# Gates as a table in DRAM, gathered for each slot; slot 0's rows, the token products and the split of expert 1 moved

## The chip, the cores and the metric

The kernel runs on one core of one Trainium2 chip. The metric is the device time of one execution in microseconds (us). The core's engines are TensorE (PE; its weight loads are PEld), VectorE (DVE), ScalarE (ACT), GpSimd (POOL) and SyncE (SP), which mostly starts DMA transfers. Each runs its own list of instructions in order and waits for the others through semaphores.

## The reference

The input `x` has 2 x 1024 tokens of 256 features. A conditioning network makes a row `c` for each token, and a mixture of experts runs on it; `x` plus its result is the output.

```python
cat = jnp.concatenate([w[0] * h, w[1] * t, w[2] * m, w[3] * n, w[4] * r, w[5] * s], axis=-1)
c = _mlp_ln(cat, int_W1, int_b1, int_W2, int_b2, int_g, int_be)
logits = jnp.einsum('bth,eh->bte', c, router_w) + router_b
topv, topi = jax.lax.top_k(logits, 2)
gates = jax.nn.softmax(topv, axis=-1)
for e in range(8):
    w = jnp.sum(gates * (topi == e), axis=-1)
    h = silu(c @ gate_w[e].T) * (c @ up_w[e].T)
    acc = acc + (h @ down_w[e].T) * w[..., None]
x = x + acc
```

`h` and `t` are layer norms of `x` with gains looked up per token, `s` likewise, and `m`, `n`, `r` add a small network's output.

## The kernel before

The work has two halves. In the first, eight **groups** of 256 tokens pass through the conditioning network. Group `g`'s result is normalised (`norm_c`), split into a float16 high and low part (`c_high`, `back_low`), and stored as rows of `c_rows` in DRAM by SP (`store_c`, 256 KB). The router's logits are taken one group later, ranked on DVE (`rank`).

In the second half each **slot** is 128 tokens of one expert. With these inputs the experts have 5, 10, 3, 1, 3, 5, 1 and 7 slots, 35 in all. POOL gathers a slot's 128 rows from `c_rows` (`gather_slot`, one indirect DMA), PE turns them (`flip_rows`), ACT and DVE split them (`rows_full`, `rows_out`), PE does the gate and up products in four quarters (`gate_up`, L1609, 24 products each), ACT the SiLU, DVE the product and split of the hidden part (`product`, `low_part`), PE the down products (`down`, L1627), ACT scales the result by the tokens' gates (`gated`), and POOL adds it to the output in DRAM (`scatter`, an indirect DMA). The rows of slot s+1 are turned in slot s, before its last quarter.

Every product is made of float16 parts, so each expert's weights are split into `w_hi` (ACT, `split_high`) and `w_lo` (DVE, `split_low`) out of `staged`, a float32 buffer for one expert that SP fills in two halves (`load_half`, 1.5 MB each; a half waits until its four old pieces are split). An expert is eight pieces. The plan of how many pieces are done by the end of each slot is computed on DVE into `ctl` (`slot_pieces`): two a slot, at most four experts ahead (`most`), at least the next slot's expert (`least`).

Slots 0 to 3 (`EARLY`) need only the first ten tiles of tokens: they hold tokens of expert 0, found by a counting product in group 7 (`early_counts`, `early_places`, `early_slots`), which uses `iota_rep`, a counter spread in two halves by ACT (`spread_iota`). While they run, DVE works out all other slots' places (`tile_places` to `slot_columns`); PE then finds, by 32 one-hot products, the token of each place (`slot_tokens`, 44 columns, L1640, in slot 3) and the gate of each place in two float16 parts (`slot_gates`, 88 columns, L1646, behind slot 3). The results of slots 0 to 3 are kept unscaled until the gates are there. POOL's part of the hand-over reads:

```python
gather_slot(EARLY + 1)
scatter(0, first=True)
gathered(EARLY + 1)
scatter(1)
gather_slot(EARLY + 2)
scatter(2)
gathered(EARLY + 2)
scatter(3)
with pool.Fori(EARLY, ahead) as s:
    gather_slot(s + 3)
    scatter(s)
    gathered(s + 3)
```

`gathered(s)` waits for the rows and tells PE. A scatter waits until the one before has landed.

## Time and profile before

| | us |
|---|---|
| median of three runs | 477.82 (474.9, 477.82, 480.63) |
| profiled execution | 477.75 |
| its span | 475.6 |
| PE busy | 419.7 (88%) |
| DVE busy | 304.9 (64%) |
| ACT busy | 256.6 (54%) |
| POOL busy | 216.3 (45%) |

The span runs from the first to the last instruction; the 2.15 us to the profiled execution's own time lie around it. Busy shares are means over very different stages, so they only say which engine to look at first. A wait in brackets behind a row names the time that the engine stood still before it and what ended that.

### The profile page before, as it was taken

Reading aid. Unit: us, or ns where it says so; the run is one execution under the profiler, and the core shown is the slowest. Engines: PE = TensorE matmul, PEld = TensorE weight load, DVE = VectorE, ACT = ScalarE, POOL = GpSimd, SP = SyncE. Lnnn points to the kernel's source line nnn. Section 1 sums busy time; section 2 is a strip of 40 time slices with the busy share of each in tenths; the row PEclk is TensorE's granted clock in tenths of the full one; section 3 lists DMA queues with packets and bytes.
Section 4 is the critical chain, followed back from the end, with each engine's and each line's share of the span. In section 5 each row is a group of like instructions: output and inputs, shape, how many; then the busy total and the mean of one; then the engine's idle time right before and its main releaser. Section 6 shows DMA issues by size and latency. Waiting matters only on the chain.

```text
span 475.6 us, 15589 instructions
## 1 busy us (share of the span) xinstructions
PE 419.7 (88%) x5115; PEld 381.1 (80%) x5116; DVE 304.9 (64%) x774; ACT 256.6 (54%) x565; POOL 216.3 (45%) x280
## 2 busy tenths in 40 slices
PE   2888899998779999597999999998999996999990
PEld 2356687777659898597999999997999996999980
DVE  2688888888636983654676766666767676344440
ACT  2633555555444543554676766666666775354540
POOL 6776755555344101546353544534545353234231
PEclk9999999999978998998999999999999999899996
DMA  7997262100116131243554355255345432111221
GB/s 233 362 337 290 68 232 67 44 22 23 33 57 236 55 108 39 35 156 53 156 166 95 103 165 157 46 153 165 48 140 168 94 102 33 18 26 33 33 33 11
DMA packets 18032, 52.26 MB, mean 110 GB/s; under 512 B 2822, under 2 KB 11398, under 8 KB 15916
## 3 DMA queue, kind: packets, MB, share of 16 engines
q1 hardware_dynamic: 9964, 38.49, 23.5%
q0 software_dynamic: 8048, 13.51, 14.9%
q8 instruction: 12, 0.20, 0.2%
q14 instruction: 8, 0.07, 0.0%
HBM read 45.30 MB, written 8.91 MB: 114 GB/s over the span
## 4 chain that ended last, share of the span: by engine, by line
PE 58%; DVE 14%; issue 9%; POOL 6%; DMA 6%; ACT 3%; DVEq 1%; SPq 1%; ACTq 0%; POOLq 0%
PE bank L1609 35%; PE bank L1627 16%; DMA out<-area_n,idx_now 3%; DMA w_lo<-in_mlp_rows 2%; DVE area_n L999 2%; POOL rstd L443 2%; PE bank L1583 2%; PE bank L1549 1%; PE bank L1646 1%; ACT area_n L673 1%; DVE w_lo L1072 1%; DVE w_hi L1034 1%; POOL w_lo L518 1%; DVE stats L1009 1%; DVE area_h L1308 1%
## 5 line engine op out<-in xcount | busy, mean ns | idle before, releaser
L1609 PE MATMUL bank<-area_h,w_hi 128*128 128x128 f16 x2240 | 198.0, 223 | 15.2 <-DVE w_lo L1072 9.9
L1609 PEld LDWEIGHTS bank<-area_h,w_hi 128*128 128x128 f16 x2240 | 153.0, 100 | 19.2 <-issue 10.6
L1609 PE MATMUL bank<-area_h,w_lo 128*128 128x128 f16 x1120 | 156.9, 222 | 0.0
L1308 DVE SCALAR_TENSOR_TENSOR area_h<-bank,area_h 128x256 f32<-128x256 f32 x140 | 59.2, 424 | 96.1 <-PE bank L1609 77.8
L1627 PE MATMUL bank<-w_hi,area_h 128*128 128x256 f16 x560 | 98.2, 273 | 1.0 <-DVE area_h L1313 1.0
L1609 PEld LDWEIGHTS bank<-area_h,w_lo 128*128 128x128 f16 x1120 | 88.2, 100 | 0.0
L816 ACT ACTIVATE area_h<-bank 128x256 f32<-128x256 f32 x140 | 53.3, 382 | 63.6 <-PE bank L1609 53.4
L606 POOL DMA_INDIRECT rows_of<-c_rows,idx_next x32 | 33.6, 1049 | 108.4 <-PE bank L1583 104.0
L1627 PE MATMUL bank<-w_lo,area_h 128*128 128x256 f16 x280 | 76.4, 273 | 0.0
L823 ACT ACTIVATE area_h<-area_h 128x256 f16<-128x256 f32 x140 | 58.1, 415 | 21.3 <-DVE area_h L1308 19.1
L1072 DVE SCALAR_TENSOR_TENSOR w_lo<-staged,w_hi (+1 forms) x64 | 58.8, 955 | 12.2 <-issue 8.3
L634 POOL DMA_INDIRECT out<-area_n,idx_now x33 | 53.2, 1613 | 27.4 <-POOL area_n L628 27.4
L1313 DVE TENSOR_TENSOR area_h<-area_h 128x256 f16<-128x256 f32 x140 | 61.3, 438 | 5.7 <-ACT area_h L823 1.5
L1627 PEld LDWEIGHTS bank<-w_hi,area_h 128*128 128x128 f16 x560 | 54.9, 98 | 8.0 <-DVE area_h L1313 1.9
L716 ACT ACTIVATE w_hi<-staged (+1 forms) x64 | 50.7, 835 | 6.0 <-issue 6.0
L602 POOL COPY idx_next<-gather_i 128x1 int32 (+1 forms) x32 | 28.5, 890 | 22.7 <-DVE gather_i L1284 20.0
L805 ACT ACTIVATE x_full<-bank,cols 128x128 f32<-128x128 f32 x72 | 29.0, 453 | 14.2 <-PE bank L1583 14.2
L512 POOL TENSOR_TENSOR w_hi<-w_hi 128x512 f16<-128x512 f32 (+1 forms) x16 | 23.7, 1500 | 17.2 <-ACT w_hi L734 17.0
L1627 PEld LDWEIGHTS bank<-w_lo,area_h 128*128 128x128 f16 x280 | 27.5, 98 | 2.7
L667 ACT ACTIVATE area_n<-area_n,shift,rstd 128x256 f32<-128x256 f32 x16 | 8.7, 592 | 36.1 <-POOL shift L449 36.1
L443 POOL TENSOR_TENSOR rstd<-var_eps,neg_half 128x2 f32<-128x2 f32 (+1 forms) x19 | 16.8, 884 | 24.3 <-DVE neg_mean L1018 17.8
L1438 PE MATMUL bank<-ident,area_n 128*128 128x128 f32 x96 | 16.0, 292 | 9.2 <-ACT area_n L667 6.1
(224 smaller groups left out, 565.1 us busy)
## 6 DMA issues: line engine op xcount, KB each, us to landing
staged<-in_moe_w SPq DMA_DIRECT2D x16, 1536.0 KB
c_rows<-w_lo SPq DMA_DIRECT2D x8, 256.0 KB, 2.2
area_h<-in_x SPq DMA_DIRECT2D x1, 1536.0 KB, 14.9
area_x<-in_x_cols SPq DMA_DIRECT2D x5, 256.0 KB, 2.8
w_hi<-in_mlp_w SPq DMA_DIRECT2D x1, 768.0 KB
w_lo<-in_int_w SPq DMA_DIRECT2D x1, 768.0 KB, 12.1
area_x<-in_x_cols SPq DMA_DIRECT2D x1, 768.0 KB, 13.3
w_hi<-in_id_rows SPq DMA_DIRECT2D x1, 576.0 KB, 17.7
```

What stands on the lines that cost most here:

```text
L602: pool.tensor_copy(idx_next[:], gather_i[:, ds(s, 1)]).then_inc(next_copied, 1)
L606: pool.indirect_dma_start(rows_of[:, 0, :], None, c_dram, bass.IndirectOffsetOnAxis(ap=idx_next[:], axis=0)).then_inc(next_gather, 16)
L634: pool.indirect_dma_start(out, bass.IndirectOffsetOnAxis(ap=idx_now[:], axis=0), y_now, None, compute_op=ALU.add).then_inc(scattered, 16)
L716: act.activation(w_hi[:, ds((q & (NBUF * NPC - 1)) * PW, PW)], staged[:, ds((q & (NPC - 1)) * PW, PW)], ACT.Copy, scale=W_SCALE).then_inc( ...
L805: act.activation(x_full[:, k, :], ps_xt[:, k], ACT.Identity, bias=cols[:, 10 + k:11 + k], scale=cols[:, 8 + k:9 + k]).then_inc(x_full_done, 1)
L816: act.activation(silu_g[:, q, :], ps_gate[q], ACT.Silu, scale=1.0 / W_SCALE).then_inc(silu_done, 1)
L823: act.activation(h_hi[:, (q - 1) * QF:q * QF, :], hidden[:, q - 1, :].rearrange("p (c n) -> p c n", c=QF), ACT.Copy).then_inc(h_hi_done, 1)
L1072: v.scalar_tensor_tensor(w_lo[:, at], staged[:, ds((q & (NPC - 1)) * PW, PW)], W_SCALE, w_hi[:, at], ALU.mult, ALU.subtract).then_inc(lo_s ...
L1308: v.scalar_tensor_tensor(hidden[:, q, :], ps_up[q], H_SCALE / W_SCALE, silu_g[:, q, :], ALU.mult, ALU.mult).then_inc(hidden_done, 1)
L1313: v.tensor_tensor(h_lo[:, q * QF:(q + 1) * QF, :], hidden[:, q, :].rearrange("p (c n) -> p c n", c=QF), h_hi[:, q * QF:(q + 1) * QF, :], A ...
L1609: last = mm(ps[:, f * P:(f + 1) * P], part[:, col:col + P], x_t[:, xp * KC + k, :], start=(i == 0), stop=(i == 3 * KC - 1))
L1627: last = mm(ps_y, hid[:, f, :], w[:, at:at + D], start=(f + i == 0), stop=(f == FC - 1 and i == 2))
```

## The change

Four things change.

- **Gates.** `slot_gates` on PE, `gate_rows` and its companion on DVE go. DVE makes a table of 2048 x 8 float32 gates (`gate_table`, in slot 2), SP stores it to DRAM (`gate_rows`, 32 bytes a piece), and POOL gathers 4 bytes for each of a slot's tokens with an indirect DMA (`gather_gate`): four for slots 0 to 3 once the table is stored, then one with each `gather_slot`. `gathered` also waits for the gate and copies it. Results of slots 0 to 3 are scaled from these and scattered without copies (`scatter_early`), in a new order.
- **Slot 0.** `flip_rows(0)` stands in group 7, ahead of the router's logits; rankings that DVE did before slot 0's rows follow behind them. Both halves of the counter are spread in group 6.
- **Token products.** `slot_tokens` runs between slots 2 and 3 instead of inside slot 3, and slot 4's rows are turned before slot 3's down products instead of behind them.
- **Expert 1.** Its first half is loaded behind store 4, the second behind store 6, the first half of expert 2 behind store 7; the split of its pieces begins in group 7. All of it is split by the end of slot 3 (16 pieces instead of 12), and `least` looks one slot further.

```diff
+        gate_dram = nc.dram_tensor("gate_rows", [T * E, 1], F32, kind="Internal").ap()
...
-            with sp.Fori(NG - NXT, NG) as g:
-                store_c(g)
-
+            store_c(4)
             load_half(1, 0)
-            sp.wait_ge(first_gather[1], 16)
+            store_c(5)
+            store_c(6)
             load_half(1, 1)
-            with sp.Fori(2, E) as e:
+            store_c(7)
+            load_half(2, 0)
+            sp.wait_ge(gate_table_ready, 1)
+            sp.dma_start(gate_dram.rearrange("(t p e) o -> p t (e o)", p=P, e=E), place[:]).then_inc(gates_stored, 16)
+            load_half(2, 1)
+            with sp.Fori(3, E) as e:
...
-            gate_step(pool.tensor_scalar(gate[:, 2], gate[:, 1], 1.0, None, ALU.add))
+            gate_step(pool.tensor_scalar(gate[:, 2], gate[:, 1], 1.0, W_SCALE * H_SCALE, ALU.add, ALU.mult))
...
-                                        bass.IndirectOffsetOnAxis(ap=idx_next[:], axis=0)).then_inc(next_gather, 16)
+                                        bass.IndirectOffsetOnAxis(ap=idx_next[:, 0:1], axis=0)).then_inc(next_gather, 16)
+                gather_gate(gate_next[:], idx_next[:, 1:2])
+
+            def gather_gate(dst, index):
+                pool.indirect_dma_start(dst, None, gate_dram, bass.IndirectOffsetOnAxis(ap=index, axis=0))\
+                    .then_inc(slot_gate_in, 16)
 
             def gathered(s):
                 pool.wait_ge(next_gather, s * 16 - 16 * (EARLY - 1))
                 pool.sem_inc(slot_x_ready, 1)
-
-
+                pool.wait_ge(slot_gate_in, s * 16 + 16)
+                pool.tensor_copy(slot_gate[:, ds(s, 1)], gate_next[:]).then_inc(slot_gate_ready, 1)
+
+
+            pool.wait_ge(gates_stored, 16)
+            for s in range(EARLY):
+                gather_gate(slot_gate[:, s:s + 1], early_gate_at[:, s:s + 1])
+            pool.sem_inc(slot_gate_ready, EARLY)
             pool.wait_ge(gather_ready, 1)
...
+            def scatter_early(s):
+
+                pool.wait_ge(y_ready, s + 2)
+                if s:
+                    pool.wait_ge(scattered, 16 * s)
+                    pool.sem_inc(ring_free, 1)
+                pool.indirect_dma_start(out, bass.IndirectOffsetOnAxis(ap=scatter_i[:, s:s + 1], axis=0), y_ring[:, s], None,
+                                        compute_op=ALU.add).then_inc(scattered, 16)
+
+            pool.wait_ge(out_init, 32)
+            pool.sem_inc(idx_copied, EARLY)
+            scatter_early(0)
+            scatter_early(1)
             gather_slot(EARLY + 1)
-            scatter(0, first=True)
             gathered(EARLY + 1)
-            scatter(1)
+            scatter_early(2)
             gather_slot(EARLY + 2)
-            scatter(2)
             gathered(EARLY + 2)
-            scatter(3)
+            scatter_early(3)
+            pool.wait_ge(scattered, 16 * EARLY)
+            pool.sem_inc(ring_free, 1)
...
-                    spread_iota(1)
+                    split_high(g - 1)
+                    split_high(g)
+                    act.wait_ge(stage_ready, HALVES + 1)
+                    split_high(NPC)
...
                     spread_iota(0)
+                    spread_iota(1)
                 if not has(g + 1):
-                    split_high(g)
+                    split_high(NPC + 1)
+                    split_high(NPC + 2)
...
+            hidden_parts(3)
+            act.wait_ge(slot_gate_in, 16 * EARLY)
+            act.wait_ge(y_taken, EARLY - 1)
+            for s in range(EARLY - 1):
+                act.activation(y_ring[:, s], y_ring[:, s], ACT.Copy, scale=slot_gate[:, s:s + 1]).then_inc(y_ready, 1)
+            act.wait_ge(y_done, EARLY)
+            act.activation(y_ring[:, EARLY - 1], ps_y, ACT.Copy, scale=slot_gate[:, EARLY - 1:EARLY]).then_inc(y_ready, 1)
+            split_high(NPC + 7)
...
+                    split_low(g)
+                    split_low(NPC)
 
             groups(dve, group)
             variance_x_c(NG + 1, NG - 1)
-            take_logits(NG - 2)
-            rank(NG - 2)
...
-                link(v.tensor_scalar(least, expert[:, 1:NS + 1], float(NPC), float(NPC), ALU.mult, ALU.add))
+                link(v.tensor_scalar(least, expert[:, 2:NS + 2], float(NPC), float(NPC), ALU.mult, ALU.add))
...
+            def gate_table():
+
+                dve.wait_ge(gates_made, 4)
+                link(v.tensor_tensor(place_k[:], picked[:], gate[:, 3:5].rearrange("p k t -> p (k t)")[:, :, None]
+                                     .to_broadcast([P, NA, E]), ALU.mult))
+                v.tensor_tensor(place[:], place_k[:, 0:NT], place_k[:, NT:NA], ALU.add).then_inc(gate_table_ready, 1)
...
             rows_out(0)
-            split_low(NG - 1)
+            take_logits(NG - 2)
+            rank(NG - 2)
+            split_low(NPC + 1)
+            split_low(NPC + 2)
...
             rows_out(2)
             slot_rows()
-            split_low(NPC)
-            split_low(NPC + 1)
+            gate_table()
             product(2, 0, False)
+            slot_tokens()
             product(2, 1, False)
             low_part(2, 0)
             slot_columns(0)
             product(2, 2, False)
             low_part(2, 1)
-            slot_experts()
+            slot_columns(1)
             product(2, 3, False)
             low_part(2, 2)
             low_part(2, 3)
             rows_out(3)
-            slot_columns(1)
-            split_low(NPC + 2)
-            split_low(NPC + 3)
+            slot_experts()
+            split_low(NPC + 4)
+            gather_index()
             product(3, 0, False)
+            scatter_index()
+            product(3, 1, False)
+            low_part(3, 0)
             slot_pieces()
-            product(3, 1, False)
-            gather_index()
-            low_part(3, 0)
-            gate_rows()
             product(3, 2, False)
             low_part(3, 1)
-            scatter_index()
+            split_low(NPC + 5)
             product(3, 3, False)
             low_part(3, 2)
             low_part(3, 3)
             rows_out(EARLY)
+            split_low(NPC + 6)
+            split_low(NPC + 7)
             bounds = load_pieces(dve, EARLY - 1)
             total = load_total(dve)
-            slot_gates()
...
+                    flip_rows(0)
...
+                if early == EARLY - 1:
+                    flip_rows(EARLY)
...
-            flip_rows(0)
-            keep_warm(3)
+            keep_warm(4)
             pe.wait_ge(lo_split, NPC)
             for s in range(EARLY):
                 slot(s, 0)
-            flip_rows(EARLY)
-            slot_gates()
+                if s == EARLY - 2:
+                    slot_tokens()
```

On PE, end of group 7 to slot 0. Names: `onehot` ends the second layer, `router_g` the logits, `rows_of` slot 0's gathered rows, `ones` warming products. Before:

```order
L1497 MATMUL bank<-w_lo,onehot 128x256
L1512 MATMUL bank<-router_g,w_hi 128x8 [waits cflip_out]
L1512 MATMUL bank<-router_g,w_hi 128x8 x3
L1583 MATMUL bank<-ident,rows_of 128x128 [waits first_gather0]
L1583 MATMUL bank<-ident,rows_of 128x128 x3
L1409 MATMUL bank<-ones 128x512 x3
L1609 MATMUL bank<-area_h,w_hi 128x128 [waits xt_ready,lo_split]
```

After:

```order
L1546 MATMUL bank<-w_lo,onehot 128x256
L1573 MATMUL bank<-ident,rows_of 128x128 [waits first_gather0]
L1573 MATMUL bank<-ident,rows_of 128x128 x3
L1561 MATMUL bank<-router_g,w_hi 128x8 [waits cflip_out]
L1561 MATMUL bank<-router_g,w_hi 128x8 x3
L1458 MATMUL bank<-ones 128x512 x4
L1658 MATMUL bank<-area_h,w_hi 128x128 [waits xt_ready,lo_split]
```

The turning moved ahead of the logits, and one warming product came in behind them.

On SP's queue, from the stores' loop to the loop over experts. Before:

```order
L401 DMA c_rows<-w_lo 128x2x512
L404 ISA
L421 REGISTER_ALU [waits c_stored]
L421 COMPARE_AND_BRANCH
L410 DMA staged<-in_moe_w 128x3072 [waits lo_split]
L410 DMA staged<-in_moe_w 128x3072 [waits stage_dma,lo_split,first_gather1]
```

After:

```order
L405 DMA c_rows<-w_lo 128x2x512 [waits c_lo_ready,c_hi_ready]
L414 DMA staged<-in_moe_w 128x3072 [waits c_stored,lo_split]
L405 DMA c_rows<-w_lo 128x2x512 [waits stage_dma,c_lo_ready,c_hi_ready]
L405 DMA c_rows<-w_lo 128x2x512 [waits c_stored,c_lo_ready,c_hi_ready]
L414 DMA staged<-in_moe_w 128x3072 [waits c_stored,lo_split]
L405 DMA c_rows<-w_lo 128x2x512 [waits stage_dma,c_lo_ready,c_hi_ready]
L414 DMA staged<-in_moe_w 128x3072 [waits c_stored,lo_split]
L433 DMA gate_rows<-place 128x16x8 [waits stage_dma,gate_table_ready]
L414 DMA staged<-in_moe_w 128x3072 [waits lo_split]
```

Loads of weights now stand between the stores, and the gate store stands behind expert 2's first half.

On POOL, from the gates' last step to the loop over slots. Before:

```order
L594 TENSOR_TENSOR vals<-gate,vals 128x32 [waits gates_made]
L602 COPY idx_next<-gather_i 128x1 [waits gates_made,c_stored,gather_ready]
L606 DMA rows_of<-c_rows,idx_next 128x512 [waits next_copied,xt_done]
L620 TENSOR_LOAD ctl [waits next_gather,ctl_ready]
L620 ISA x2
L638 ISA [waits out_ready]
L638 COPY idx_end<-scatter_i 128x2
L602 COPY idx_next<-gather_i 128x1
L606 DMA rows_of<-c_rows,idx_next 128x512 [waits next_copied,xt_done]
L626 COPY idx_now<-scatter_i 128x1
L628 COPY area_n<-area_n 128x256 [waits y_ready]
L634 DMA out<-area_n,idx_now 2176x256 [waits ring_free,out_init,idx_copied]
```

After:

```order
L615 DMA slot_gate<-gate_rows,early_gate_at 128x1 [waits gates_made,gates_stored]
L615 DMA slot_gate<-gate_rows,early_gate_at 128x1 x3
L606 COPY idx_next<-gather_i 128x2 [waits c_stored,gather_ready]
L610 DMA rows_of<-c_rows,idx_next 128x512 [waits next_copied,xt_done]
L615 DMA gate_next<-gate_rows,idx_next 128x1
L622 COPY slot_gate<-gate_next 128x1 [waits next_gather,slot_gate_in]
L635 TENSOR_LOAD ctl [waits ctl_ready]
L635 ISA x2
L652 ISA [waits out_ready]
L652 COPY idx_end<-scatter_i 128x2
L659 DMA out<-area_n,scatter_i 2176x256 [waits out_init,y_ready]
L659 DMA out<-area_n,scatter_i 2176x256 [waits y_ready,scattered]
```

The wait for the stored table and the four gate gathers came ahead of slot 4's rows, a gate gather and its copy behind them, and two scatters follow where slot 5's gather stood.

## Rows read from the trace of the kernel before

**Rows 1.** List of waits, whole run, TensorE: waiter, awaited, us in total, times, longest.

```profile
PE bank L1609 <- DVE w_lo L1072: 9.9, 4, 3.7
```

**Rows 2.** Windows: us, busy us of five engines (instructions), granted clock, DMA share, GB/s.

```profile
114.00:116.00 2.00, 2.00 (x14) 1.79 (x13) 1.04 (x2) 1.99 (x4) 0.00 (x0) 1.00 0.39 131
126.00:139.00 13.00, 9.28 (x54) 7.12 (x54) 5.97 (x31) 4.42 (x10) 5.02 (x6) 0.86 0.14 42
139.00:152.00 13.00, 12.37 (x137) 12.06 (x138) 6.28 (x27) 4.78 (x12) 5.14 (x4) 0.74 0.52 174
```

**Rows 3.** Timeline of TensorE: start, us, line, operation, count, idle before and releaser.

```profile
127.15 0.75 PE L1487 MATMUL bank<-early_row,w_hi 128*128 128x4 f16 x10 [2.47 <-DVE w_hi L1149]
...
134.93 0.27 PE L1497 MATMUL bank<-w_lo,onehot 96*128 96x256 bf16 x1
...
139.63 0.61 PE L1609 MATMUL bank<-area_h,w_hi 128*128 128x128 f16 x4 [2.75 <-DVE w_lo L1072]
...
152.13 0.39 PE L1609 MATMUL bank<-area_h,w_hi 128*128 128x128 f16 x4
...
178.76 0.27 PE L1627 MATMUL bank<-w_hi,area_h 128*128 128x256 f16 x1
...
182.17 0.39 PE L1583 MATMUL bank<-ident,rows_of 128*128 128x128 f16 x4
182.40 5.37 PE L1646 MATMUL bank<-w_hi 128*128 128x88 f16 x32
...
217.47 0.61 PE L1583 MATMUL bank<-ident,rows_of 128*128 128x128 f16 x4 [3.02 <-POOLq L611]
```

**Rows 4.** Timelines of ScalarE and VectorE, group 7 and slot 27.

```profile
123.97 1.91 ACT L740 ACTIVATE area_x<-iota 128x2048 f16<-128x2048 f32 x1
...
125.97 0.18 DVE L1144 TENSOR_TENSOR early_row<-area_x,early_place 128x40 f16<-128x40 f16 x1 [2.18 <-ACT area_x L740]
...
135.36 0.76 DVE L961 BATCH_NORM_STATS2 stats<-bank 128x6 f32<-128x256 f32 x2 [6.25 <-PE bank L1497]
...
399.94 3.57 DVE L1072 SCALAR_TENSOR_TENSOR w_lo<-staged,w_hi  x4 [0.36 <-issue]
```

**Rows 5.** Timeline of the sync engine's queue, first two halves of expert 1.

```profile
144.36 0.36 SPq L410 DMA_DIRECT2D staged<-in_moe_w  x1
...
150.73 23.48 SPq L410 DMA_DIRECT2D staged<-in_moe_w  x2
```

**Rows 6.** DMA view: a queue (packets, MB, share); an issue (KB, us to landing).

```profile
q0 software_dynamic: 8048, 13.51, 14.9%
...
c_rows<-w_lo SPq DMA_DIRECT2D x8, 256.0 KB, 2.2
```

**Rows 7.** Tile idx_now: the landing time of the scatters.

```profile
DMA to landing us min/median/max: 3.7/3.8/6.5
```

**Rows 8.** Timeline of POOL: one scatter (L634) and five gathers (L606).

```profile
197.69 1.60 POOL L634 DMA_INDIRECT out<-area_n,idx_now  x1 [0.92 <-POOL area_n L628]
...
200.53 1.33 POOL L606 DMA_INDIRECT rows_of<-c_rows,idx_next  x1 [0.89 <-POOL idx_next L602]
...
214.61 1.03 POOL L606 DMA_INDIRECT rows_of<-c_rows,idx_next  x1 [0.89 <-POOL idx_next L602]
...
219.98 1.02 POOL L606 DMA_INDIRECT rows_of<-c_rows,idx_next  x1 [0.90 <-POOL idx_next L602]
...
228.54 1.02 POOL L606 DMA_INDIRECT rows_of<-c_rows,idx_next  x1 [3.42 <-PE bank L1583]
...
236.76 1.02 POOL L606 DMA_INDIRECT rows_of<-c_rows,idx_next  x1 [3.40 <-PE bank L1583]
```

**Rows 9.** Chain that ended last: start, us, engine, line, count.

```profile
223.38 4.07 PE bank L1609 x72
...
403.73 5.82 PE bank L1609 x72
```

**Rows 10.** Groups of instructions: busy us, mean ns, idle before and releaser.

```profile
L716 ACT ACTIVATE w_hi<-staged (+1 forms) x64 | 50.7, 835 | 6.0 <-issue 6.0
```

More of the change, by code:

```diff
@@ L621, in _, with scatter @@
             pool.wait_ge(out_ready, 1)
-            def scatter(s, first=False):
-                if not first:
-                    pool.wait_ge(scattered, s * 16)
+            def scatter(s):
+                pool.wait_ge(scattered, s * 16)
                 pool.tensor_copy(idx_now[:], scatter_i[:, ds(s, 1)]).then_inc(idx_copied, 1)
@@ L770, in group @@
                     act.wait_ge(hot_ready, 2)
-                if has(g - 1):
+                if has(g - 1) and has(g + 1):
                     split_high(g - 1)
@@ L811, in hidden_parts @@
                 for q in range(NQ + 1):
-                    if q == NQ - 1 and not (isinstance(s, int) and s == EARLY - 1):
+                    if q == (NQ if isinstance(s, int) and s == EARLY - 1 else NQ - 1):
                         rows_full(s + 1)
@@ L1218, in tile_places @@
                 beside(v.memset(per_slot, float(PER_SLOT)))
-                beside(v.memset(split_f[:, 0:EARLY], float(NPC + PPH)))
+                beside(v.memset(split_f[:, 0:EARLY], float(2 * NPC)))
                 beside(v.memset(ctl[:, ENDS:ENDS + 1], EARLY - 1))
@@ L1514, in route_logits, with flip_rows @@
                 last.then_inc(logits_done, 1)
+            def flip_rows(s):
+                if isinstance(s, int) and s < EARLY:
+                    pe.wait_ge(first_gather[s], 16)
+                else:
+                    pe.wait_ge(slot_x_ready, s + 1)
+                place = s if isinstance(s, int) and s < EARLY else 0
+                for k in range(KC):
+                    for part in range(2):
+                        last = mm(ps_xt[:, k], rows_of[:, place, part * D + k * P:part * D + (k + 1) * P], ident16[:],
+                                  start=(part == 0), stop=(part == 1))
+                last.then_inc(xt_done, 1)
             def group(g):
@@ L1535, in group @@
                 second_layer(g)
+                if not has(g + 1):
+                    flip_rows(0)
                 if opening:
@@ L1574, in _ @@
             groups(pe, group)
-            def flip_rows(s):
-                if isinstance(s, int) and s < EARLY:
-                    pe.wait_ge(first_gather[s], 16)
-                else:
-                    pe.wait_ge(slot_x_ready, s + 1)
-                place = s if isinstance(s, int) and s < EARLY else 0
-                for k in range(KC):
-                    for part in range(2):
-                        last = mm(ps_xt[:, k], rows_of[:, place, part * D + k * P:part * D + (k + 1) * P], ident16[:],
-                                  start=(part == 0), stop=(part == 1))
-                last.then_inc(xt_done, 1)
             def gate_up(s, buf):
@@ L1595, in gate_up @@
                         route_logits(NG - 1)
-                    if early == EARLY - 1 and q == 1:
-                        slot_tokens()
                     if q == NQ - 1 and early != EARLY - 1:
@@ L1639, in slot_tokens @@
                 for a in range(NA):
[L1640 to L1647 removed]
+                    last = mm(ps_token, col_hot[:, :, a], row_val[:, :, a], start=(a == 0), stop=(a == NA - 1))
                 last.then_inc(slots_done, 1)
```

97 lines of the change are left out of this document (45 added, 52 removed).

## The prediction

> **What bounds the kernel now.** I read the list of waits first, for TensorE. From slot 7 on it hardly waits: the slots follow each other every 8.22 us, the distance of two POOL gathers that a slot's turning of rows releases (228.54 and 236.76) [rows 8]. What can be gained lies where TensorE does wait. The waits put down to VectorE's low weight parts come to 9.9 us in four places, the longest 3.7 [rows 1]: slot 0, slot 5, slot 19, slot 28. By the split plan (two pieces a slot) slot 19's pieces are done five slots earlier, so whatever stops TensorE there is not this change's matter; slot 5 lies inside the stretch that I cost as a whole below.
>
> The window table comes next [rows 2]. From 126 to 152 us the granted clock averages 0.86 and then 0.74, full speed being 1.00: the engine runs partly at the lower of its two levels, 1.2 GHz, after it stood still for 2.47 and 2.75 us [rows 3]. At half speed for a share h of a window the mean is 1 - h/2, so 0.14 of 13 us and 0.26 of 13 us of work are lost: 1.8 and 3.4 us.
>
> Last the timelines of TensorE, VectorE and POOL between group 7 and slot 7. There is the biggest single thing: 5.37 us of gate products between slots 3 and 4 [rows 3], and behind them POOL's chain of scatters and gathers, which makes TensorE wait 3.02 us in slot 6 [rows 3].
>
> I follow five moments: t2, the end of group 7's second layer (its last row starts at 134.93, so 135.2 now); S1, the start of slot 1 (152.13); F4, the turning of slot 4's rows (182.17); F7, that of slot 7's (217.47) [rows 3]; S7, the start of slot 7 (223.38) [rows 9].
>
> **The change part by part.** *Group 7.* Spreading the second half of the counter (1.91 us on ScalarE, ending at 125.88) keeps VectorE idle for 2.18 us, and TensorE then waits for the early products [rows 3, 4]. After the change it follows the first half in group 6, in ScalarE's idle time, and VectorE need not wait: 2.15 us less, since its own chain needs all of the rest. The three weight pieces that ScalarE now does there take 0.83 us each [rows 10] and lie before the SiLU, which waits for TensorE; the half of expert 1 that the third needs is loaded behind store 4, near 115 us (the window of 131 GB/s [rows 2]), and a half takes 6.4 us (the next transfer goes out at 150.73) [rows 5]. If the clock then stays up, the 1.8 us come too; I take half, 0.85, because only part of that stretch lies ahead of t2. So t2 = 135.2 - 2.15 - 0.85 = 132.2; the bounds are 131.3 (all of it) and 134.2 (only one us of everything).
>
> *Slot 0.* Before, VectorE's statistics start at 135.36 [rows 4], then come two rankings' worth of work, the two halves of slot 0's rows and a weight piece, and slot 0 begins at 139.63 [rows 3], 4.4 us after t2. Afterwards rows are turned at t2, VectorE does its statistics (0.76 in the row, 1.4 with what closes them, an estimate), then the two halves of the rows (0.75, an estimate): slot 0 begins at t2 + 2.25, and TensorE fills nearly all of it (turning, router logits, four warming products). I therefore let slot 0 run at full clock. Before it takes 12.5 us, 3.4 of it lost to the clock, so 9.1 without; of VectorE's two added pieces (3.57 us for four, so 0.89 each [rows 4]) I let 0.65 of 1.8 show, since the moved rankings run beside TensorE's first quarters: 9.75, and S1 = t2 + 12.0 = 144.2. With the clock still down it would be 147.
>
> *Slots 1 to 3.* VectorE bounds them. It loses the gate rows, and gets piece 11, the gate table (two operations on 256 and 128 columns) and the second index; the token products only move. Now the end of slot 3's gate and up products (178.76) is 26.6 us behind S1 [rows 3]; I count 27.0.
>
> *Slot 4's rows.* POOL may gather them only after the gate table is stored and four early gates are gathered. The store sits on SP behind the first half of expert 2, which waits for piece 11 (about S1 + 8) and takes 5.3 us (an estimate: 6.4 in the row of the first half [rows 5], which early gathers ran beside): it is issued at S1 + 13.3. It consists of 2048 pieces of 32 B. No row shows such a store. From below: the 256 pieces of 1 KB of one c store land in 2.2 us [rows 6]. From above: an average packet of POOL's queue costs 14.9% of 16 engines over 475.6 us by 8048, 0.141 us [rows 6], and 128 of them in line on one engine 18 us, with 1.4 us of start (below) 19.4. In between: in the window of a c store the engines are busy for 0.39 x 2 us x 16 by 256 pieces = 49 ns each [rows 2], so 128 in line take 6.3; 16 of 49 ns leave 1.4 of the 2.2 for the start, together 7.7. I take this, the same queue to the same memory. Gates stored: S1 + 21.0. Then four gathers of 1.3 (1.02 in the row and a gap, an estimate), the copy 0.3, its 0.9 us gap, and 2.8 us from a gather's start to TensorE's turning (214.61 to 217.47) [rows 3, 8]: F4 = S1 + 30.3 = 174.5, against 182.17. TensorE could have had it at S1 + 27; the store costs 3.3 us here, of which VectorE's late parts of slot 3 hide nearly one.
>
> *F4 to slot 7.* The gate products go, but not one for one: POOL's chain is last here before and after. Its new order is scatter 0, scatter 1, gather 5, scatter 2, gather 6, scatter 3, a wait for its landing, gather 7, and each gather brings a gate gather whose landing POOL awaits before the next scatter. From F4: 3.0 to scatter 0 (gate in, copy, registers); 3.8 landing [rows 7] and 0.4 to scatter 1; 2.84 scatter to gather (197.69 to 200.53); 4.7 for rows and gate to land and the copy; 2.84 and 4.7 again; 3.8 to 6.5 for scatter 3, middle 5.15, and 1.9 to gather 7; 2.8 and 1.3 for the gate until TensorE is told [rows 3, 8]. Sum 33.4, F7 = 207.9. TensorE has waited, as it did at 217.47, and I give it the same 5.9 us from there to S7 [rows 3, 9]: 213.8, against 223.38. At full clock it would be 8.22 - 4.07 = 4.15 [rows 8, 9]. The gain at S7 is 9.6 us.
>
> *Slots 7 to 27.* A gate gather and a copy more per slot on POOL: 1.3 + 0.5 on a cycle of 5.37 (214.61 to 219.98, no wait for TensorE) [rows 8] makes 7.2, below 8.22. Cost nothing, hidden by POOL's 3.4 us wait for TensorE.
>
> *Slot 28.* At the end of the one slot of expert 6 the old plan forces four pieces: 3.57 us on VectorE, TensorE waits 3.7 [rows 1] and then does 72 products in 5.82 instead of 4.07 [rows 4, 9]. The new plan starts four pieces ahead and reaches 64 one slot earlier. Gain 3.7 - 0.4 (my estimate of what an expert's change costs anyway) + 1.75 = 5.0.
>
> The sum, against the profiled execution's 477.75 (475.6 of span, and the median of the runs is 477.82): 477.75 - 9.6 - 5.0 = **463.1 us**.
>
> **The rivals.** *The store is slow.* If a 32-byte write costs what POOL's mean packet costs, the store takes 19.4 instead of 7.7, and F4, F7, S7 all move by 11.7: 474.8, no change. For it: the pieces are a thirty-second of the nearest row's. Against: they carry almost no data. If each piece costs two passes of 49 ns, it is 14 us and 469. The Trainium skill has a rule that speaks for this ("DMA: Bandwidth & Descriptors", Specifications): transfers below 512 B are done as read-modify-write and miss line rate. No run so far shows 32-byte writes, so the rule keeps its chance here.
>
> *The store is quick.* With 4 us or less F4 is TensorE's own S1 + 27: 459.8; with the clock up behind slot 7's rows as well, 458.
>
> *POOL becomes the bound of every slot, slower.* From slot 7 on POOL's cycle has 8.22 - 5.37 = 2.85 us to spare. If the 4-byte gather, its landing and the copy cost more than that, each of 27 slots pays the excess: at 4 us added, 27 x 1.15 = 31 us, 494. It is slower than before from 3.4 us added. Against it: the gate's landing is covered by the scatter that POOL issues in between.
>
> *The early gain stays out.* Clock low in slot 0 again, or VectorE the later one: 467 to 470.
>
> **How the numbers follow.** Forecast 0.55; quick store 0.20; slow store 0.12 (half of it two passes, half as far as no change); early gain out 0.08; POOL bound 0.05. Three runs of before span 474.9 to 480.63, so about 1% is what a measurement can tell. Range: 454 (quick store, clock and group 7 all good) to 472, which leaves out the worst of the slow store, and POOL as the bound. Faster by over 1% (below 473) 0.88; within 1% 0.06; slower 0.06.
>
> **What would show it.** Right: TensorE starts slot 0 near 134.5 with a clock of 1.00; no wait of VectorE for the counter; no block of 44-column products behind slot 3; the gate store's landing near 165; TensorE's waits now put down to POOL, in slots 3, 4 and 6; slot 28 without a stop. Wrong: a store that lands within 3 us or after 15; POOL without waits for TensorE from slot 8 on; half clock in slot 0.

## The result and the profile after

The changed kernel takes **460.74 us** (median of four runs, 460.11 to 462.01); the kernel before, with one more run beside these than in the table above, 479.23 us. The ratio is 0.9629, 95% interval 0.9552 to 0.9705. The forecast was 463.0 with a range of 454 to 472. The profiled execution took 461.35 us, 459.5 of it span. The sum is nearly right, but by luck: two errors in it cancel.

TensorE's list of waits answers to [rows 1] (what it waits for: total us, times, longest):

```profile
PE bank L1573 <- POOLq L620: 7.7, 3, 4.0
PE bank L1658 <- DVE w_lo L1113: 3.2, 2, 1.6
PE bank L1658 <- DVE area_h L1353: 2.6, 2, 2.5
```

The waits for VectorE's low parts fell from 9.9 to 3.2 us: slots 0 and 28 are gone from them. POOL's row hand-over (L620) now stops TensorE three times, ahead of the turning of the rows of slots 4, 5 and 7.

The two stretches of [rows 2]:

```profile
126.00:139.00 13.00, 12.08 (x122) 10.30 (x121) 9.15 (x37) 8.13 (x17) 7.40 (x8) 1.00 0.43 139
139.00:152.00 13.00, 12.63 (x183) 11.36 (x180) 11.31 (x47) 7.48 (x19) 6.46 (x4) 1.00 0.18 67
```

The granted clock is 1.00 in both, where it was 0.86 and 0.74. TensorE's timeline gives the moments:

```profile
121.19 0.18 PE L1530 MATMUL bank<-early_chosen,before 128*128 128x10 f16 x1
125.55 0.74 PE L1536 MATMUL bank<-early_row,w_hi 128*128 128x4 f16 x10 [0.33 <-DVE w_hi L1190]
131.80 0.39 PE L1573 MATMUL bank<-ident,rows_of 128*128 128x128 f16 x4
134.34 0.38 PE L1658 MATMUL bank<-area_h,w_hi 128*128 128x128 f16 x4 [0.43 <-DVE area_h L1234]
144.06 0.39 PE L1658 MATMUL bank<-area_h,w_hi 128*128 128x128 f16 x4
...
172.32 0.40 PE L1573 MATMUL bank<-ident,rows_of 128*128 128x128 f16 x4 [1.45 <-POOLq L620]
...
185.92 0.40 PE L1573 MATMUL bank<-ident,rows_of 128*128 128x128 f16 x4 [2.22 <-POOLq L620]
...
208.17 0.61 PE L1573 MATMUL bank<-ident,rows_of 128*128 128x128 f16 x4 [4.00 <-POOLq L620]
...
213.79 0.39 PE L1658 MATMUL bank<-area_h,w_hi 128*128 128x128 f16 x4
...
390.10 0.39 PE L1658 MATMUL bank<-area_h,w_hi 128*128 128x128 f16 x4 [0.27 <-issue]
```

The wait for the counter is down from 2.47 to 0.33 us. Group 7's second layer ends at 131.80 (t2), slot 0 starts at 134.34, slot 1 at 144.06 (S1), slot 4's rows are turned at 172.32 (F4), slot 7's at 208.17 (F7; its four products take 0.61 us instead of 0.40: half clock), slot 7 starts at 213.79 (S7). Slot 28 starts without a stop; in [rows 9] it began with 5.82 us for 72 products.

SP's and POOL's timelines, and the list of DMA issues (KB, median us to landing), show the new store and what happens in slot 6:

```profile
158.03 0.38 SPq L433 DMA_DIRECT2D gate_rows<-place  x1
...
192.27 0.36 SPq L414 DMA_DIRECT2D staged<-in_moe_w  x1
```

```profile
gate_rows<-place SPq DMA_DIRECT2D x1, 64.0 KB, 4.1
```

```profile
192.41 0.96 POOL L615 DMA_INDIRECT gate_next<-gate_rows,idx_next  x1 [0.30 <-issue]
...
198.67 0.27 POOL L622 COPY slot_gate<-gate_next 128x1 f32<-128x1 f32 x1 [5.30 <-DMA gate_next<-gate_rows,idx_next]
...
204.62 1.00 POOL L610 DMA_INDIRECT rows_of<-c_rows,idx_next  x1 [0.85 <-POOL idx_next L606]
...
211.03 0.99 POOL L610 DMA_INDIRECT rows_of<-c_rows,idx_next  x1 [0.84 <-POOL idx_next L606]
```

The store of 2048 pieces lands in 4.1 us. Slot 6's gates, asked for at 192.41, just behind the load of expert 3's first half (192.27), let POOL go on only at 198.67. From slot 7 on a POOL cycle is 211.03 - 204.62 = 6.41 us.

### The profile page after: what moved, and what is told of

The parts are those of the page before. It is cut to its first block, busy times and chain, and to the rows that moved or that the text cites. A ratio compares the mean times of both kernels' runs of the same rounds, so it can differ in the third digit from the quotient of the medians.

```text
span 459.5 us, 15544 instructions
## 1 busy us (share of the span) xinstructions
PE 409.0 (89%) x5084; PEld 370.7 (81%) x5085; DVE 302.9 (66%) x775; ACT 256.1 (56%) x564; POOL 265.8 (58%) x338
## 4 chain that ended last, share of the span: by engine, by line
PE 52%; issue 13%; DVE 12%; DMA 9%; POOL 8%; ACT 2%; SPq 1%; DVEq 1%; POOLq 0%; ACTq 0%
PE bank L1658 33%; PE bank L1678 15%; DMA rows_of<-c_rows,idx_next 3%; DMA w_lo<-in_mlp_rows 3%; DVE area_n L1040 2%; POOL rstd L451 2%; DMA out<-area_n,scatter_i 2%; PE bank L1573 2%; PE bank L1612 1%; ACT area_n L700 1%; DVE w_hi L1075 1%; POOL slot_gate L615 1%; DVE stats L1050 1%; DVE area_n L1044 1%; POOL out L659 1%
## 5 line engine op out<-in xcount | busy, mean ns | idle before, releaser
L1658 PE MATMUL bank<-area_h,w_hi 128*128 128x128 f16 x2240 | 192.7, 220 | 7.6 <-DVE w_lo L1113 3.2
L1658 PEld LDWEIGHTS bank<-area_h,w_hi 128*128 128x128 f16 x2240 | 150.0, 98 | 11.1 <-issue 7.4
L1658 PE MATMUL bank<-area_h,w_lo 128*128 128x128 f16 x1120 | 154.9, 220 | 0.0
L1678 PE MATMUL bank<-w_hi,area_h 128*128 128x256 f16 x560 | 99.6, 275 | 1.0 <-DVE area_h L1358 0.9
L1658 PEld LDWEIGHTS bank<-area_h,w_lo 128*128 128x128 f16 x1120 | 86.3, 98 | 0.0
L648 POOL DMA_INDIRECT out<-area_n,idx_now x29 | 50.9, 1755 | 26.0 <-POOL area_n L642 20.7
L1358 DVE TENSOR_TENSOR area_h<-area_h 128x256 f16<-128x256 f32 x140 | 59.2, 423 | 6.0 <-ACT area_h L855 2.4
L615 POOL DMA_INDIRECT gate_next<-gate_rows,idx_next x32 | 31.4, 981 | 9.8 <-issue 8.5
L622 POOL COPY slot_gate<-gate_next 128x1 f32 (+1 forms) x32 | 26.6, 832 | 8.5 <-DMA gate_next<-gate_rows,idx_next 8.5
L606 POOL COPY idx_next<-gather_i 128x2 int32 (+1 forms) x32 | 27.7, 864 | 2.5 <-DMA out<-area_n,scatter_i 2.5
## 6 DMA issues: line engine op xcount, KB each, us to landing
w_lo<-in_int_w SPq DMA_DIRECT2D x1, 768.0 KB, 13.3
```

The lines of the kernel that those rows point to most:

```text
L615: pool.indirect_dma_start(dst, None, gate_dram, bass.IndirectOffsetOnAxis(ap=index, axis=0))\
L648: pool.indirect_dma_start(out, bass.IndirectOffsetOnAxis(ap=idx_now[:], axis=0), y_now, None, compute_op=ALU.add).then_inc(scattered, 16)
L1358: v.tensor_tensor(h_lo[:, q * QF:(q + 1) * QF, :], hidden[:, q, :].rearrange("p (c n) -> p c n", c=QF), h_hi[:, q * QF:(q + 1) * QF, :], A ...
L1658: last = mm(ps[:, f * P:(f + 1) * P], part[:, col:col + P], x_t[:, xp * KC + k, :], start=(i == 0), stop=(i == 3 * KC - 1))
L1678: last = mm(ps_y, hid[:, f, :], w[:, at:at + D], start=(f + i == 0), stop=(f == FC - 1 and i == 2))
```

## The experiments

Executions of one kernel differ by some us before group 7 (its first early product began between 118 and 123 us). So I compare stages, from the starts in TensorE's timeline of each profiled run: first early product to t2; t2 to S1; S1 to F4; F4 to slot 8's start (S8), which holds POOL's hand-over; slot 27 to slot 29. t2 is the start of the first product behind the second layer. The runs were taken in several sessions: medians are held against the changed kernel's 460.74, ratios against the runs of the kernel before of the same session.

| kernel | median us | to t2 | t2-S1 | S1-F4 | F4-S8 | slot 27-29 |
|---|---|---|---|---|---|---|
| before | 479.23 | 14.39 | 17.09 | 30.04 | 49.29 | 21.87 |
| changed | 460.74 | 10.61 | 12.26 | 28.26 | 49.67 | 16.86 |
| counter back in group 7 | 463.36 | 14.43 | 12.27 | 28.29 | 51.60 | 16.89 |
| slot 0 late | 463.32 | 10.61 | 13.42 | 28.17 | 48.18 | 16.85 |
| slot 0 and two pieces late | 463.74 | 10.61 | 15.51 | 28.33 | 48.22 | 16.85 |
| plan late | 459.23 | 10.60 | 12.27 | 28.15 | 43.75 | 23.04 |
| load held | 457.36 | 10.60 | 12.27 | 28.13 | 46.14 | 16.88 |
| POOL order | 457.78 | 10.63 | 12.27 | 28.26 | 48.01 | 16.92 |
| POOL order, load held | 459.44 | 10.61 | 12.26 | 27.27 | 50.03 | 16.92 |
| plan that catches up | 457.23 | 10.61 | 12.26 | 28.37 | 42.64 | 18.61 |
| the same, POOL order | 459.34 | 10.61 | 12.27 | 28.41 | 45.71 | 20.25 |

Each row of stages is one profiled execution. F4 to S8 varies even where an edit leaves POOL's order, the plan and the load alone: 49.67 in the changed kernel, 51.60 with the counter back, 48.18 and 48.22 with slot 0 late, 51.11 with the store in large pieces below. A difference of less than some 2 us in this column therefore shows nothing by itself.

**The plan as late as before.**

```diff
-link(v.tensor_scalar(least, expert[:, 2:NS + 2], float(NPC), float(NPC), ALU.mult, ALU.add))
-link(v.tensor_scalar(least, least, float(E * NPC), None, ALU.min))
+link(v.tensor_scalar(least, expert[:, 1:NS + 1], float(NPC), float(NPC), ALU.mult, ALU.add))
+link(v.tensor_scalar(least, least, float(E * NPC), float(2 * NPC), ALU.min, ALU.max))
...
-                          float(2 * NPC), ALU.add, ALU.min))
+                          float(NPC + PPH), ALU.add, ALU.min))
```

> The changed kernel, but the plan of weight pieces starts four pieces later (at 12, held at 16 or more, since 16 are split by then) and demands an expert's pieces one slot later, as the kernel before had it. Theory (the plan was what stopped TensorE in slot 28): the wait of about 3.7 us ahead of slot 28 and its half clock come back, slots 0 to 27 stay as they are; 460.7 + 5.0 = 465.7 us, at least 464.5. Rival (the wait went because everything ahead of it moved, or the pieces were done in time anyway): slot 28 starts without a wait and the time stays within 1 us of 460.7.

458.27 to 462.51 us, not slower. Both theories were wrong in part: slot 28's stop is back, and yet the time is not. TensorE's timeline, SP's and POOL's in this run:

```profile
385.47 0.60 PE L1658 MATMUL bank<-area_h,w_hi 128*128 128x128 f16 x4 [3.79 <-DVE w_lo L1113]
```

```profile
207.62 0.36 SPq L414 DMA_DIRECT2D staged<-in_moe_w  x1
```

```profile
188.23 1.08 POOL L615 DMA_INDIRECT gate_next<-gate_rows,idx_next  x1 [0.30 <-issue]
...
190.62 0.18 POOL L622 COPY slot_gate<-gate_next 128x1 f32<-128x1 f32 x1 [1.31 <-DMA gate_next<-gate_rows,idx_next]
```

The stop costs 23.04 - 16.86 = 6.2 us between slots 27 and 29. But expert 3's first half goes out at 207.62, the gates of slot 6 are there 2.4 us after their issue instead of 6.3, and the hand-over takes 43.75 instead of 49.67: 5.9 us. What the earlier plan gives in slot 28 it takes in slot 6. The next run tests whether that is because it asks for that half beside gather 6.

**The load held.**

```diff
+sp.wait_ge(scattered, 16 * EARLY)
 with sp.Fori(3, E) as e:
```

> The changed kernel; SP issues expert 3's first half only after scatter 3 has landed (near 203 us, instead of near 192). Theory (the earlier plan asks for that half beside gather 6, whose gate then takes 6 us to land instead of 2.3, and TensorE pays with its wait and half clock in slot 6): gate 6 lands within 3 us, slot 6's wait is under 0.5 us, from slot 4's turning of rows to slot 7's start 35.5 us instead of 41.5, slot 28 still without a stop; 454 to 455.5 us. Rival (the gate is late for another reason, or the held half comes too late and stops TensorE in slots 8 to 10): 459 us or more, with waits for the low parts in those slots.

SP, POOL and slot 7's turning of rows on TensorE:

```profile
197.97 0.36 SPq L414 DMA_DIRECT2D staged<-in_moe_w  x1
```

```profile
189.66 1.64 POOL L616 DMA_INDIRECT gate_next<-gate_rows,idx_next  x1 [0.30 <-issue]
...
192.64 0.19 POOL L623 COPY slot_gate<-gate_next 128x1 f32<-128x1 f32 x1 [1.34 <-DMA gate_next<-gate_rows,idx_next]
```

```profile
204.69 0.40 PE L1574 MATMUL bank<-ident,rows_of 128*128 128x128 f16 x4 [1.75 <-POOLq L621]
```

With the load behind it, gate 6 is quick again (3.0 us to the copy). The cause is shown for this gate. The half now runs beside gather 7, so a wait of 1.75 us stays, and of the 5.9 us 3.5 come back (46.14; 2.0 against the shortest of the five kernels named above); ratio to before 0.9564 (0.9476 to 0.9652).

It is not only gates that suffer. In the kernel with slot 0 late (below) gate 6 is out ahead of the same half, which goes out at 192.72, and the gate lands within 2.3 us. There scatter 3, behind it, pays: POOL waits for its landing and goes on 7.6 us after its issue, against 4.1 in the changed kernel (199.48 to 203.59).

```profile
193.62 1.63 POOL L659 DMA_INDIRECT out<-area_n,scatter_i  x1 [0.62 <-issue]
...
201.25 0.49 POOL L606 COPY idx_next<-gather_i 128x2 int32 x1 [5.99 <-DMA out<-area_n,scatter_i]
```

**POOL's order, alone and with the load held.**

```diff
-scatter_early(0)
-scatter_early(1)
 gather_slot(EARLY + 1)
+scatter_early(0)
 gathered(EARLY + 1)
-scatter_early(2)
+scatter_early(1)
 gather_slot(EARLY + 2)
+scatter_early(2)
 gathered(EARLY + 2)
 scatter_early(3)
+gather_slot(EARLY + 3)
 pool.wait_ge(scattered, 16 * EARLY)
...
```

> The changed kernel, with POOL's hand-over in another order: gather 5 ahead of scatter 0, gather 6 ahead of scatter 2, gather 7 ahead of the wait for scatter 3's landing. Theory (TensorE's waits in slots 4 and 6, 2.2 and 4.0 us, are POOL's order, and the half clock of slot 6's end follows from the second): both waits go, slot 7 starts 5 to 7 us earlier than 213.95, 454 to 456 us. Rival 1 (VectorE's pieces and products take their place, as in slot 4's waits of 1.5 and 2.5): 1 to 3 us, 458 to 460. Rival 2 (the gate gathers beside the weight loads set the rows' landing, whatever their order): under 1 us.

> The changed kernel with both edits: POOL's hand-over in the other order (gathers ahead of scatters), and expert 3's first half held behind scatter 3. Theory (POOL's chain sets slots 4 to 6, and the load beside it kept the new order from showing): no wait for POOL in slots 4 to 6, from slot 4's turning to slot 7's start 31 to 33 us; 451 to 453.5 us. Rival (VectorE's products and pieces are next in slots 4 to 6): 35 us there, the time of the kernel with the held load alone.

Alone: 456.15 to 460.85 us. Slot 4's wait is gone, slot 6's is not: POOL still stands for gate 6 beside the load.

```profile
200.22 0.30 POOL L622 COPY slot_gate<-gate_next 128x1 f32<-128x1 f32 x1 [4.88 <-DMA gate_next<-gate_rows,idx_next]
```

With the load held, slot 7 starts 35.33 us behind F4 (41.47 in the changed kernel), then comes the next collision: the second half goes out at 206.92, gather 8 at 207.64, and slot 8's rows are late (SP, POOL, TensorE):

```profile
206.92 0.35 SPq L414 DMA_DIRECT2D staged<-in_moe_w  x1
```

```profile
207.64 1.00 POOL L611 DMA_INDIRECT rows_of<-c_rows,idx_next  x1 [0.84 <-POOL idx_next L607]
```

```profile
213.86 0.35 PE L1577 MATMUL bank<-ident,rows_of 128*128 128x128 f16 x3 [4.69 <-POOLq L621]
```

So POOL's order by itself isn't the lever here: with the earlier hand-over slot 8 meets the load instead of slot 7. Both theories missed. The first run's median is 3 us lower, the size of its rival 1, though the wait that stays is the one of rival 2, the gates beside the load. Its stages show only 1.7 us of this (48.01), no more than the column varies, so where the 3 us come from stays open.

**A late plan that catches up.** The late plan as above, and three pieces in slots 10 and 11; then the same with POOL's other order.

```diff
-beside(v.memset(per_slot, float(PER_SLOT)))
+beside(v.memset(per_slot[:, 0:10], float(PER_SLOT)))
+beside(v.memset(per_slot[:, 10:12], float(PER_SLOT + 1)))
+beside(v.memset(per_slot[:, 12:NS], float(PER_SLOT)))
```

> The changed kernel with the late plan (weight pieces counted from 12, at least 16, an expert's pieces demanded one slot later), and three pieces instead of two in slots 10 and 11. Theory (the early plan's one good is slot 28, its one harm is expert 3's first half beside gather 6; a late plan that catches up in between has the good without the harm): that half goes out near 207, behind gather 7; no wait for POOL in slot 6, from slot 4's turning of rows to slot 8's start 43.8 us instead of 49.7; slot 28 starts without a stop and runs at full clock; slots 10 and 11 cost under 0.6 us each; 453.5 to 455.5 us. Rival (three pieces in a slot stop TensorE as four do): 1.5 to 4 us in slots 11 and 12, 457 us or more.

> The kernel with the late plan that catches up, and POOL's hand-over with the gathers ahead of the scatters. Theory (with the load out of the way POOL's order is what is left in slots 4 to 6): slots 4 to 6 without waits for POOL, 1 to 3 us below the kernel with the late plan alone, 451 to 454. Rival (VectorE's products and pieces bound slots 4 to 6 then, or gather 7 falls beside the load): no difference, or up to 3 us more.

Alone it has the shortest hand-over of all, 42.64 us, against 43.8 expected. Slot 28 still stops, for 2.02 us at full clock, since slot 27 still has two pieces; and from slot 8 to 27 it takes 160.89 us instead of 159.46, 0.7 for each slot with three. Ratio to before 0.9583 (0.9528 to 0.9639), to be held against 0.9629 (0.9552 to 0.9705): the intervals overlap. That this kernel and the one with the held load beat the changed one, by some 3.5 us of their medians (2 to 3 by the ratios), rests on the stages and isn't shown by the times alone. With POOL's order it is no better (459.34): slot 7's turning again waits 3.05 us for POOL, and the stop of 2.03 us at slot 28 is followed by half clock here (20.25 us from slot 27 to 29). This wait at slot 7 has no load beside it (the half goes out at 210.75); its cause was not looked into.

The kernel without POOL's order also stops for 3.14 us ahead of slot 5's rows, and still keeps the full clock behind that stop:

```profile
182.40 0.40 PE L1575 MATMUL bank<-ident,rows_of 128*128 128x128 f16 x4 [3.14 <-POOLq L620]
```

```profile
182.00:190.00 8.00, 7.23 (x104) 6.71 (x105) 2.24 (x6) 3.31 (x9) 4.06 (x5) 1.00 0.23 35
```

**The counter back in group 7.**

```diff
     else:
+        spread_iota(1)
         split_high(g - 1)
         split_high(g)
...
         spread_iota(0)
-        spread_iota(1)
```

> The changed kernel, with the second half of the counter spread in group 7 again, ahead of the three weight pieces that ScalarE has there now. Theory (VectorE's early places wait for the counter, and all of group 7's end and slot 0 behind it): group 7's second layer ends 2 to 4 us later, slot 0 and all slots behind with it; 462.7 to 464.7 us. Rival (the gain of t2 came from elsewhere, the counter is covered by VectorE's other work): t2 within 0.5 us of 131.8 and the time within 1 us.

```profile
126.18 0.74 PE L1536 MATMUL bank<-early_row,w_hi 128*128 128x4 f16 x10 [2.48 <-DVE w_hi L1190]
```

```profile
120.00:134.00 14.00, 11.03 (x66) 8.73 (x64) 7.16 (x32) 7.86 (x12) 3.90 (x5) 0.88 0.13 39
```

The stop is back at 2.48 us, the granted clock falls to 0.88, and t2 is 14.43 us behind the first early product, as in the kernel before. 463.36 us, as the theory had it. The counter is the whole gain of t2: 3.8 us, 2.15 of stop and the rest clock (0.12 of 14 us is 1.7).

**Slot 0 late, and then two pieces late as well.**

```diff
-    if not has(g + 1):
-        flip_rows(0)
...
+flip_rows(0)
 keep_warm(4)
...
+take_logits(NG - 2)
+rank(NG - 2)
 rows_out(0)
-take_logits(NG - 2)
-rank(NG - 2)
```

and in the second kernel besides, on VectorE:

```diff
     rank(g - 2)
-    split_low(g)
-    split_low(NPC)
...
 rows_out(0)
+split_low(NG - 1)
+split_low(NPC)
```

> The changed kernel, with the rows of slot 0 turned behind all of group 7's work again and VectorE's logits and ranking ahead of slot 0's rows. Theory (the order is worth about 2 us of VectorE and keeps TensorE at full clock): slot 0 starts 1.5 to 2.5 us later than 134.34, behind an idle TensorE of over 2 us, the granted clock of 139 to 152 us falls to about 0.75, slot 1 starts 4 to 6 us later than 144.06; 464 to 466.5 us. Rival 1 (the clock was up for group 7's sake alone): only the 2 us, about 462.7. Rival 2 (the gate store and POOL's chain end later than TensorE at slot 4 and take it up): under 1 us.

> The changed kernel with slot 0's rows turned late, as in the earlier run, and besides VectorE's low parts of expert 0's last piece and of expert 1's first piece behind slot 0's rows instead of in group 7. Theory (what brought slot 0 forward and kept the clock up is the pieces split in group 7; the order of turning is worth only 1.2 us): slot 0 starts 4 to 4.5 us after its rows are turned (2.54 in the changed kernel), behind an idle TensorE of over 2.5 us, the granted clock of the 13 us behind falls below 0.85, from the rows' turning to slot 1 15 to 16.5 us instead of 12.3; 464 to 467 us. Rival 1 (the wait is longer, but the clock stays up): 14 us there. Rival 2 (group 7 ends earlier by what the two pieces take, and it evens out): under 1 us.

TensorE at slot 0, and the window from t2 on, of the first and then of the second:

```profile
134.26 0.38 PE L1656 MATMUL bank<-area_h,w_hi 128*128 128x128 f16 x4 [1.75 <-DVE area_h L1236]
```

```profile
131.00:144.00 13.00, 11.25 (x153) 10.26 (x153) 10.02 (x46) 6.62 (x16) 7.17 (x6) 1.00 0.53 185
```

```profile
136.31 0.61 PE L1656 MATMUL bank<-area_h,w_hi 128*128 128x128 f16 x4 [2.53 <-DVE w_lo L1113]
```

```profile
132.00:147.00 15.00, 12.47 (x151) 11.49 (x151) 12.74 (x47) 6.71 (x17) 6.79 (x6) 0.89 0.47 160
```

The order alone costs a stop of 1.75 us, no clock, and 1.2 us from t2 to S1. With the two pieces behind slot 0's rows as well the stop is 2.53 us, the clock falls to 0.89, and it is 3.25 us. So in these two profiled executions the pieces in group 7, not the order, keep the clock up. That is 3.25 of the 4.8 us by which this stage shrank. The other 1.6 are about what the clock took more in the kernel before (0.26 of 13 us there, 0.11 of 15 here: 1.7 us); why it fell for longer there wasn't taken apart. The medians say 2.6 and 3.0 us more; that of the first rests on runs of 459.36 (the profiled one) to 465.21 and doesn't decide.

**The store in large pieces.**

```diff
-sp.dma_start(gate_dram.rearrange("(t p e) o -> p t (e o)", p=P, e=E), place[:]).then_inc(gates_stored, 16)
+sp.dma_start(gate_dram.rearrange("(p t e) o -> p t (e o)", p=P, e=E), place[:]).then_inc(gates_stored, 16)
```

> The changed kernel, with the gate table stored as one piece of 512 B for each partition (128 pieces) instead of 2048 of 32 B; the rows of the table then lie in another order, and the gates that the slots gather are other tokens'. Theory (the pieces are cheap, 4.1 us is mostly the start and the end of one store): it lands in 2 to 3 us, and slot 4's turning of rows moves by that 1 to 2 us at most, to TensorE's own. Rival (each 32-byte piece pays a read and a write): 2.2 us or less against 4.1, with 2 us at slot 4's rows. Where the landing time stays at 4 us, neither the pieces nor their size matter.

Its landing, and the window behind it:

```profile
gate_rows<-place SPq DMA_DIRECT2D x1, 64.0 KB, 1.6
```

```profile
160.00:172.00 12.00, 11.76 (x148) 11.38 (x146) 7.66 (x29) 3.69 (x9) 6.13 (x8) 0.86 0.05 13
```

One run, 462.13 us. The same 64 KB land in 1.6 us in 128 pieces and in 4.1 in 2048. The store in 2048 pieces is itself not always the same: 3.1 us with slot 0 late and with POOL's order and the load held, 4.1 to 4.3 in the other kernels. So small pieces cost 1.5 to 2.7 us.

```profile
gate_rows<-place SPq DMA_DIRECT2D x1, 64.0 KB, 3.1
```

The Trainium skill ("DMA: Bandwidth & Descriptors", Specifications) says that transfers below 512 B are done as read-modify-write and miss line rate. The runs agree with its direction, but whether the time goes into such reads or only into the number of pieces was not tested. Of the 14 us that I gave two passes nothing is seen.

Slot 4's rows, without a wait for POOL, come no earlier (28.28 us behind S1), since slot 3's products ran here at a granted clock of 0.86 against 1.00; why it fell, no row shows.

**More gate gathers for each slot.** One and two more, into columns that nobody reads. The cut shows the edit for one; the last number differs for two.

```diff
 gather_gate(gate_next[:], idx_next[:, 1:2])
+for more in gate_more:
+    pool.indirect_dma_start(more[:], None, gate_dram, bass.IndirectOffsetOnAxis(ap=idx_next[:, 1:2], axis=0))\
+        .then_inc(more_in, 16)
...
 pool.wait_ge(slot_gate_in, s * 16 + 16)
+pool.wait_ge(more_in, s * 16 - 48)
```

> The changed kernel with one more gather of 128 gates behind each slot's own, into a column that nobody reads. Theory A (POOL's issue time alone counts, 6.41 + 1.25 = 7.7 us a slot against 8.20): no change in slots 7 to 27. Theory B (from the run with two more, where POOL's cycles were 9.0 and 13.0 in turn, the long one beside a weight load): 7.8 and about 10.5 in turn, so that every second slot waits some 2 us for POOL and drops to half clock behind it; 480 to 500 us.

> The changed kernel with two more gathers of 128 gates behind each slot's own, into columns that nobody reads. Theory (POOL's cycle of a slot is 6.41 us without waits, against 8.20 of TensorE; one more such gather is 1.25 to 1.3): the cycle becomes 8.9 to 9.0, POOL is the bound from slot 7 on, the slots follow every 8.9 us, 27 x 0.7 = 19 us more, 478 to 482. Rival (the gathers hide in POOL's waits for landings): slots stay at 8.20 and the time within 2 us of 460.7.

One more (one run): 467.62 us. From slot 8 to 27 it takes 160.20 us against 159.46: hidden, theory A. Of the 7 us 6 lie between F4 and S8 (55.72 against 49.67), in slot 6, where POOL stands 6.21 us for the gathers beside the load and TensorE 8.34:

```profile
203.00 0.19 POOL L627 COPY slot_gate<-gate_next 128x1 f32<-128x1 f32 x1 [6.21 <-DMA gate_more<-gate_rows,idx_next]
```

```profile
213.83 0.40 PE L1578 MATMUL bank<-ident,rows_of 128*128 128x128 f16 x2 [8.34 <-POOLq L624]
```

Two more (one run): 524.24 us, far over the 478 to 482 expected. TensorE's wait for POOL, and POOL's gathers:

```profile
PE bank L1578 <- POOLq L624: 46.3, 23, 5.0
```

```profile
251.94 1.10 POOL L611 DMA_INDIRECT rows_of<-c_rows,idx_next  x1 [0.86 <-POOL idx_next L607]
...
260.94 1.00 POOL L611 DMA_INDIRECT rows_of<-c_rows,idx_next  x1 [0.84 <-POOL idx_next L607]
...
272.02 0.19 POOL L627 COPY slot_gate<-gate_next 128x1 f32 x1 [2.81 <-DMA gate_more<-gate_rows,idx_next]
...
273.94 1.00 POOL L611 DMA_INDIRECT rows_of<-c_rows,idx_next  x1 [0.86 <-POOL idx_next L607]
```

Without a load beside it a cycle is 9.0 us, as counted; with one, 13.0. So the rival "POOL becomes the bound" is real, between one and two gathers more than the change has.

## Why the prediction was right, and where it was not

*t2.* Right in cause, small in size: it gave the clock half of its 1.8 us; the run with the counter put back shows all of it (3.8 instead of 3.0).

*Slot 0.* S1 came 12.26 us behind t2, 12.0 forecast, with the clock up. The prediction names a weight piece among what goes, but prices neither it nor the order of turning and ranking by itself; the pieces split in group 7 are worth more (2.1 against 1.2 us), and with them late the clock fell.

*The gate store.* **This term failed first**: 4.1 us, 7.7 forecast, all but the rival of the quick store (4 us or less, chance 0.20). The step from "49 ns for a piece of 1 KB" to "128 pieces of 32 B in line" was wrong: against 512-byte pieces the 1920 more cost 1.5 to 2.7 us, 120 in line on each of 16 engines, so by estimate 0.01 to 0.02 us each. F4 came 28.26 us behind S1, not 30.3, and 1.45 of that is still a wait for POOL. The store took 3.6 us less than forecast, but it was issued 14.0 us behind S1 instead of 13.3, and from its landing to F4 it was 10.2 us instead of 9.3. Where it landed in 3.1 us (POOL's order, load held), F4 came 27.27 behind S1, near the 27 that the prediction gave TensorE alone.

*F4 to slot 7.* **The second error, with the other sign**: 41.47 us, 39.3 forecast. Where no load is beside it (late plan) the same chain takes 35.54, 31.36 of it to F7, so that 33.4 was too much and the half clock that the prediction put behind slot 7's rows doesn't come. What the prediction didn't see is that the earlier plan moves expert 3's first half from behind gather 7 to gather 6, where it costs 5.9 us between these two executions. The prediction costed the plan at slot 28 alone. S7 at 213.79, to the 213.8 forecast, is luck: the store's error and this one cancel.

*Slots 7 to 27.* POOL's cycle is 6.41 us (7.2 forecast), hidden.

*Slot 28.* 21.87 - 16.86 = 5.0 us, the forecast. Undone, it costs 6.2.

The forecast's 463.1 and the 461.35 of the profiled run differ by 1.75. Small steps that I had no term for (0.8 us over slots 7 to 27, 0.8 behind slot 29) were not looked into.

## What to carry to other kernels

A plan that asks for work earlier also moves the transfers that this work releases; look for what stands in their new place, above all small gathers that somebody waits for. A gain and a loss from one edit can lie 180 us apart and cancel, so undo the edit and compare stages, not totals. Where a stop shrinks, read the granted clock behind it as well, for the length of the stop didn't decide it in these runs: at slot 0 the clock outlived 1.75 us and fell behind 2.53, at slot 28 it outlived 2.02 in one kernel and fell behind 2.03 in another, and ahead of slot 5's rows it outlived 3.14.
